# Node picks of an edge kernel: one bf16 product over three exact parts of a 21-node window, projections split in the preparation, three sum tables

**Profiler page.** One profiled execution on the slowest core, in us unless ns is written; L12 is line 12 of the kernel. 1 busy time (PEld: TensorE's weight loads), 2 busy tenths in 40 slices (PEclk: granted clock), 3 DMA queues, 4 the chain that ended last, 5 costly groups with the idle time before them and its releaser, 6 DMA issues. The chain is left out here.

```text
span 5210.6 us, 113198 instructions
## 1 busy us (share of the span) xinstructions
PE 4788.2 (92%) x33000; PEld 3572.2 (69%) x33000; DVE 4214.7 (81%) x15782; ACT 1933.3 (37%) x4190; POOL 4025.0 (77%) x2551
## 2 busy tenths in 40 slices
PE   5888899999999999999999999999999999999955
PEld 4566567777777777767777777777777777777633
DVE  6666788888888888888888888888888888888835
ACT  3455543434334333434333334343334332222212
POOL 3677777777777776778888888888888888888873
PEclk9999999999999999999999999999999999999977
DMA  9767765666566555566666666666666665555566
GB/s 331 167 126 124 125 128 106 109 107 110 99 118 110 107 105 104 105 114 112 110 109 114 109 111 107 122 117 111 113 111 112 105 116 88 86 91 88 82 126 231
DMA packets 927910, 621.22 MB, mean 119 GB/s; under 512 B 586089, under 2 KB 807274, under 8 KB 926771
## 3 DMA queue, kind: packets, MB, share of 16 engines
q1 hardware_dynamic: 465148, 477.31, 31.5%
q0 software_dynamic: 359184, 86.77, 27.5%
q10 hardware_dynamic: 102980, 49.90, 3.5%
HBM read 451.83 MB, written 161.80 MB: 118 GB/s over the span
## 5 line engine op out<-in xcount | busy, mean ns | idle before, releaser
L1278 POOL DMA_INDIRECT flow<-flow_sb,slot_u x2488 | 3938.0, 1583 | 1004.0 <-issue 668.0
L1221 ACT ACTIVATE hidden<-ps_h 128x512 f32<-128x512 f32 x782 | 467.1, 597 | 2156.2 <-PE ps_h L1174 2156.2
L1115 PE MATMUL ps_s<-tile_sb,hot 128*128 128x193 bf16 x11454 | 1196.9, 250 | 0.6 <-DVE hot L982 0.2
L982 DVE TENSOR_SCALAR hot<-count,offset 128x512 bf16<-128x512 uint16 (+1 forms) x3426 | 1077.9, 373 | 4.8
L1115 PEld LDWEIGHTS ps_s<-tile_sb,hot 128*128 128x128 bf16 x11454 | 1017.5, 101 | 86.7 <-issue 47.5
L1161 PE MATMUL ps_z<-w_second,hidden 128*128 128x128 f32 x6256 | 934.3, 294 | 0.0
L1161 PEld LDWEIGHTS ps_z<-w_second,hidden 128*128 128x128 f32 x6256 | 781.3, 196 | 181.2 <-issue 181.2
L1000 DVE SCALAR_TENSOR_TENSOR both<-ps_z,col 128x512 f32<-128x512 f32 x782 | 535.7, 685 | 435.0 <-PE ps_z L1161 433.9
L1183 PEld LDWEIGHTS ps_f<-message,same 128*128 128x128 f32 x4976 | 655.1, 192 | 301.7 <-issue 296.1
L1171 PE MATMUL ps_h<-maskedT,w_edge 128*128 128x512 f32 x1564 | 834.4, 616 | 0.0
L1174 PE MATMUL ps_h<-onehot,window 128*128 128x512 f32 x1564 | 802.3, 595 | 0.0
(11 more groups left out here) (123 smaller groups left out, 3337.8 us busy)
## 6 DMA issues: line engine op xcount, KB each, us to landing
keys_sb<-row_keys SPq DMA_DIRECT2D x622, 256.0 KB, 3.6
edges_sb<-in_edge_attr SPq DMA_DIRECT2D x782, 128.0 KB
window<-proj SPq DMA_DIRECT2D x782, 64.0 KB
order_sb<-order_keys SPq DMA_DIRECT2D x160, 256.0 KB
flow<-flow_sb,slot_u POOLq DMA_INDIRECT x2488
stash<-in_order ACTq DMA_DIRECT2D x160, 196.0 KB
tile_sb<-stash SPq DMA_DIRECT2D x80, 392.0 KB, 4.0
parts<-flow SPq DMA_DIRECT2D x56, 448.0 KB, 8.2
```

Source lines behind the costliest of these rows:

```text
L982: nc.vector.tensor_scalar(hot[:, u % HOT, 0:unit["width"]], keep["count"][:, 0:unit["width"]], offset[:, c % 2, at:at + 1], None, ALU.is_e ...
L1115: last = nc.tensor.matmul(ps_s[:, q % 3, side * SPAN:(side + 1) * SPAN], hot[:, u % HOT, b * P:(b + 1) * P], tile_sb[:, unit["lot"] % FIN, ...
L1221: act.activation(hidden[:, b % 2, :], ps_h[:], ACT.Relu).then_inc(hidden_made, 1)
L1278: pool.indirect_dma_start(out=tables[t], out_offset=bass.IndirectOffsetOnAxis(ap=slot_u[:, k % 4, t:t + 1], axis=0), in_=flow_sb[:, k % 4, ...
```

**Old kernel.**

- time, median of 3: 5215.34 us (5215.2 to 5220.03)
- profiled execution: its time, its span: 5212.39 us, 5210.6 us
- busy: PE, PEld, DVE, ACT, POOL: 92%, 69%, 81%, 37%, 77%
- mean granted TensorE clock: 0.971
- DMA over the span: 621.22 MB, mean 119 GB/s
- first, last indirect add issued: 160.27 us, 5095.17 us
- GpSimd idle ahead of its indirect adds, whole span: 1004.0 us, of it 668.0 us "issue"
- node phase, 5100 to 5210 us: 270 GB/s; tables read as 56 loads of 448.0 KB

**Computes.**

```python
def _L0_gnn_ref(x, edge_index, edge_attr, Wo1, bo1, Wo2, bo2, Wi1, bi1, Wi2, bi2, Wn1, bn1, Wn2, bn2):
    n_nodes = x.shape[0]
    row, col = (edge_index[0], edge_index[1])
    edge_in = jnp.concatenate([x[col], edge_attr], axis=1)
    out_mask = (row < col).astype(x.dtype)[:, None]
    in_mask = (row > col).astype(x.dtype)[:, None]
    flow_out = jax.ops.segment_sum(_mlp2(edge_in, Wo1, bo1, Wo2, bo2) * out_mask, row, num_segments=n_nodes)
    flow_in = jax.ops.segment_sum(_mlp2(edge_in, Wi1, bi1, Wi2, bi2) * in_mask, row, num_segments=n_nodes)
    flow = jnp.concatenate([flow_in, flow_out], axis=1)
    return _mlp2(flow, Wn1, bn1, Wn2, bn2)
edge_index = jnp.stack([src, dst])          # src, dst: 400000, in the order of dst
h = jnp.maximum(_layernorm(x, axis=-1), 0.0)
x = x + _L0_gnn_ref(h, edge_index, edge_attr_64, ...)
```

**Modification.**

- A projection is stored as three bf16 parts that add up to the f32 value (first part by ScalarE, rest by VectorE, second part by ScalarE, last part by GpSimd), 6 x 128 bf16 per node in place of 2 x 128 f32.
- The window is 21 nodes in place of 64: 126 rows of 128 bf16. The one-hot matrix is bf16, with three ones in a column, since row p stands for key p // 3; the pick is one bf16 product in place of one f32 product.
- Three sum tables in place of four; the four DMAs of a group take them in turn, so that a DMA waits for the one three before it. The node phase reads three tables, and GpSimd adds nothing there.
- The preparation is unrolled in Python, with the column transposes and masks of the edge lists interleaved into the projection steps, in PSUM banks of their own; VectorE makes a column that GpSimd made.
- The repair phase is changed to match.

The diff, cut to its core:

```diff
 HID = 128
 TILES = 4
 GROUP = TILES * P
-WINDOW = 64
+WINDOW = 21
+PICKS = 2 * 3 * WINDOW
 EPS = 1e-5
-EARLY = 36
-LATE = 12
+EARLY = 27
+LATE = 9
 CLEARING = 3
+TABLES = 3
 
 SPACING = (3, 4, 4, 5, 5)
...
-    proj = dram("proj", (sh.padded, 2 * HID))
+    proj = dram("proj", (sh.slots, PARTS * HID), BF16)
...
-    tables = [dram(f"flow{t}", (sh.slots + P, FEAT)) for t in range(TILES)]
+    tables = [dram(f"flow{t}", (sh.slots + P, FEAT)) for t in range(TABLES)]
...
-            def norm(turn):
-                for r in range(2):
-                    s = turn * 2 + r
-                    if not isinstance(turn, int) or (s + 1) * STEP > J // 2:
-                        pool.wait_ge(rstd_made, 2)
-                    nodes = bass.ds(s * STEP, STEP)
-                    if not isinstance(turn, int) or turn > 0:
-                        pool.wait_ge(hT_tr, s - 1)
-                    pool.tensor_tensor(normed[:, r, :, :], x_sb[:, nodes, :],
-                                       rstd[:, nodes].unsqueeze(2).to_broadcast([P, STEP, FEAT]),
-                                       ALU.mult).then_inc(normed_made, 1)
-            run_turns(pool, turns, norm)
-            for b in range(NB):
-                pool.wait_ge(slot_copied, b + 1)
-                groups = block_groups(b)
-                pool.tensor_scalar(cols[:, groups, C_REL], cols[:, groups, C_SLOT], spare[:, 0:1], None, ALU.subtract)
+            def norm(s):
+                if (s + 1) * STEP > J // 2:
+                    pool.wait_ge(rstd_made, 2)
+                if s >= 2:
+                    pool.wait_ge(hT_tr, s - 1)
+                pool.tensor_tensor(normed[:, s % 2, :, :], x_sb[:, nodes_of(s), :],
+                                   rstd[:, nodes_of(s)].unsqueeze(2).to_broadcast([P, STEP, FEAT]),
+                                   ALU.mult).then_inc(normed_made, 1)
+
+            def third(s):
+                pool.wait_ge(second_made, s + 1)
+                pool.tensor_tensor(proj_parts[:, s % 2, :, 2, :], proj_rest[:, s % 2, :, :],
+                                   proj_parts[:, s % 2, :, 1, :], ALU.subtract).then_inc(third_made, 1)
+            for s in range(steps + 2):
+                if s < steps:
+                    norm(s)
+                if s >= 2:
+                    third(s - 2)
...
-            def step(s, r, turn):
+            def first_part(s):
 
                 for part, tiles in enumerate((slice(0, FIRST), slice(FIRST, STEP))):
                     act.wait_ge(proj_done, 2 * s + part + 1)
-                    if part == 0 and (not isinstance(s, int) or s >= 2):
-                        act.wait_ge(proj_stored[r], turn * 16)
-                    act.activation(proj_sb[:, r, tiles, :].rearrange("p t n -> p (t n)"),
-                                   ps_proj[:, tiles.start * 2 * HID:tiles.stop * 2 * HID],
-                                   ACT.Copy).then_inc(proj_copied, 1)
-                act.wait_ge(proj_copied, 2 * s + 2)
-                lot = STEP * 2 * HID
-                act.dma_start(proj.rearrange("(p j) n -> p (j n)", j=J)[:, bass.ds(s * lot, lot)],
-                              proj_sb[:, r, :, :].rearrange("p t n -> p (t n)")).then_inc(proj_stored[r], 16)
-
-            def body(turn):
-                for r in range(2):
-                    s = turn * 2 + r
-                    if not isinstance(s, int) or s + 1 < steps:
-                        relu_nodes(s + 1, 1 - r)
-                    step(s, r, turn)
-            relu_nodes(0, 0)
-            run_turns(act, turns, body)
-
-            for b in range(NB):
+                    if part == 0 and s >= 2:
+                        act.wait_ge(proj_stored[s % 2], s // 2 * 16)
+                    act.activation(proj_parts[:, s % 2, 2 * tiles.start:2 * tiles.stop, 0, :],
+                                   ps_proj[:, tiles.start * 2 * HID:tiles.stop * 2 * HID]
+                                   .rearrange("p (m h) -> p m h", h=HID), ACT.Copy).then_inc(proj_copied, 1)
+
+            def second_part(s):
+                act.wait_ge(proj_rest_made, 2 * s + 2)
+                act.activation(proj_parts[:, s % 2, :, 1, :], proj_rest[:, s % 2, :, :],
+                               ACT.Copy).then_inc(second_made, 1)
+
+            def store(s):
+                act.wait_ge(third_made, s + 1)
+                lot = 2 * STEP * PARTS * HID
+                act.dma_start(proj.rearrange("(p m) n -> p (m n)", p=P)[:, s * lot:(s + 1) * lot],
+                              proj_parts[:, s % 2, :, :, :].rearrange("p m k h -> p (m k h)")
+                              ).then_inc(proj_stored[s % 2], 16)
+
...
+            square(0)
+            root(0)
+            square(1)
+            relu_nodes(0)
+            for s in range(steps):
+                if s + 1 < steps:
+                    relu_nodes(s + 1)
+                if s >= 2:
+                    store(s - 2)
+                first_part(s)
+                if s == 0:
+                    root(1)
+                if s >= 1:
+                    second_part(s - 1)
...
+            def rest_of(s):
+
+                for part, tiles in enumerate((slice(0, FIRST), slice(FIRST, STEP))):
+                    dve.wait_ge(proj_copied, 2 * s + part + 1)
+                    if part == 0 and s >= 2:
+                        dve.wait_ge(third_made, s - 1)
+                    m = slice(2 * tiles.start, 2 * tiles.stop)
+                    nc.vector.tensor_tensor(proj_rest[:, s % 2, m, :],
+                                            ps_proj[:, tiles.start * 2 * HID:tiles.stop * 2 * HID]
+                                            .rearrange("p (m h) -> p m h", h=HID),
+                                            proj_parts[:, s % 2, m, 0, :], ALU.subtract).then_inc(proj_rest_made, 1)
...
+            def slot_column(b):
+                groups = block_groups(b)
+                dve.wait_ge(col_tr, 2 * b + 1)
+                nc.vector.tensor_copy(cols[:, groups, C_SLOT], column_psum(2 * b))
+                nc.vector.tensor_scalar(cols[:, groups, C_REL], column_psum(2 * b), spare[:, 0:1], None,
+                                        ALU.subtract).then_inc(slot_copied, 1)
...
+            third_col = third_row[:].rearrange("p m k -> p (m k)")[:, 0:P]
+            link(nc.vector.tensor_tensor(third_col, third_col, ident[:], ALU.mult))
+            nc.vector.tensor_reduce(pid[:], third_col, AX_X, ALU.add)
...
         edges_sb = sb("edges_sb", [P, 4, TILES, FEAT])
         keys_sb = sb("keys_sb", [P, 4, 2, GROUP], U16)
-        window = sb("window", [P, 4, HID])
+        window = sb("window", [P, 4, HID], BF16)
...
-        onehot = sb("onehot", [P, 2, GROUP])
+        onehot = sb("onehot", [P, 2, GROUP], BF16)
...
-                    sp.dma_start(window[:, r, :],
-                                 proj[bass.ds(first, WINDOW), :].rearrange("n (d h) -> (n d) h", d=2)
-                                 ).then_inc(window_in[r], 16)
+                    sp.dma_start(window[0:PICKS, r, :],
+                                 proj.rearrange("(n d) c -> n (d c)", d=2)[bass.ds(first, WINDOW), :]
+                                 .rearrange("n (m h) -> (n m) h", h=HID)).then_inc(window_in[r], 16)
...
-                    nc.tensor.matmul(ps_h[:], window[:, b % 4, :], onehot[:, b % 2, :],
+                    nc.tensor.matmul(ps_h[:], window[0:PICKS, b % 4, :], onehot[0:PICKS, b % 2, :],
                                      start=False, stop=True).then_inc(first_done, 1)
...
                 for t in range(TILES):
-                    if k:
-                        pool.wait_ge(added[t], 16 * k)
+                    turn, c = divmod(TILES * k + t, TABLES)
+                    if turn:
+                        pool.wait_ge(added[c], 16 * turn)
                     pool.indirect_dma_start(
-                        out=tables[t],
+                        out=tables[c],
                         out_offset=bass.IndirectOffsetOnAxis(ap=slot_u[:, k % 4, t:t + 1], axis=0),
                         in_=flow_sb[:, k % 4, t, :], in_offset=None, compute_op=ALU.add,
-                    ).then_inc(added[t], 16)
-            for t in range(TILES):
-                pool.wait_ge(added[t], 16 * plan.n_scattered)
+                    ).then_inc(added[c], 16)
...
-        parts = sb("parts", [P, RING, TILES, LOT])
-        pairs = sb("pairs", [P, 2, 2, LOT])
+        parts = sb("parts", [P, RING, TABLES, LOT])
+        pairs = sb("pairs", [P, 2, LOT])
...
-        @block.gpsimd
-        def _(pool):
-            def back(turn, k):
-                s, r, r4 = turn * 4 + k, k % 2, k % RING
-                pool.wait_ge(parts_in[r4], (turn + 1) * (16 * TILES))
-                if not isinstance(s, int) or s >= 2:
-                    pool.wait_ge(flow_added, s - 1)
-                pool.tensor_tensor(pairs[:, r, 1, :], parts[:, r4, 2, :], parts[:, r4, 3, :],
-                                   ALU.add).then_inc(back_made, 1)
-            run_steps_of_four(pool, 0, back)
-
```

(162 more changed lines are left out.)

107 lines of the change are left out of this document (60 added, 47 removed).

**Outcome.** Change in run time: +0.73%.

| | before | after |
|---|---|---|
| time, median | 5216.33 us (5215.2 to 5220.03) | 5255.63 us (5249.64 to 5259.97) |
| ratio, 95% interval | | 1.0073 (1.0056 to 1.0091) |
| profiled execution: its time, its span | 5212.39, 5210.6 us | 5249.64, 5247.9 us |
| mean granted TensorE clock | 0.971 | 0.928 |

The change is slower by 0.7%; 4980 us was predicted, with 0.04 for slower.

What follows compares the result with a forecast made beforehand. The prediction took GpSimd's indirect adds and TensorE to bound the edge phase. Savings of 180 and 30 us (pick), 15 (node phase) and 10 (preparation) summed to 235 us, giving 4980 us, range 4930 to 5070 us.

Steps and rivals of the forecast that it cites:

- the cheaper pick: Edge phase: the pick falls from 1.03 us a group to 0.39 or less, saving 180 us plus 30 us until GpSimd is full.
- The preparation gains about 10 us: Preparation: clears of a table and masks move behind its loop and it takes on the splits, about 10 us gained.
- 180 us in the stages with one sorted group in four: Edge phase, one-in-four stages: the cheaper pick saves 0.7 us at each of 256 positions, 180 us, until GpSimd is full.
- The first stage, with one sorted group in three: Start of the edge phase: the cheaper pick saves 0.3 us at each of 100 positions, 30 us.
- GpSimd is full in the stages behind: Edge phase, one-in-five stretch and scattered tail: indirect adds at 1.88 us each fill GpSimd, so the pick gains nothing.
- A table fewer costs little: Edge phase: the awaited DMA is three issues back, 5.5 us, but an add lands in 3.3 us, so little is lost.
- The node phase gains 15 us: Node phase: it reads 6.3 MB less, up to 23 us at 270 GB/s, of which 15 us were taken.
- The forecast's own way to a slower end: Edge phase: if adds land only after 7 us under load, three tables allow one per 2.33 us, ending near 6060 us.

**Why the prediction was wrong.**

The kernel took 5255.6 us where 4980 us was forecast. The kernel got slower because of the preparation: it ends 130 us later, more than the edge phase and the node phase together gain (73 and 20 us). Against the forecast the preparation misses by 140 us (130 lost, 10 forecast as gained), the cheaper pick by 104 (106 gained when changed alone, 210 forecast) and three tables in place of four by 36 (forecast as next to nothing); the node phase came out 5 us better.

**"The preparation gains about 10 us": the step that failed.** The forecast counted what leaves the preparation and took on the splits into three bf16 parts without a price. The splits make one loop through GpSimd, TensorE, ScalarE and a store's landing, over two buffers. ScalarE's program had the second part of step s-1 behind the first part of step s. The first part of step s writes a buffer that the store of step s-2 must have left, so it waits for that store's landing. The store stands behind the ReLU of step s+1 in ScalarE's program, and the ReLU waits for a norm that stands behind GpSimd's last part of step s-2. So the last part (4.3 us), the norm (1.6), the turning by TensorE (1.7), the store to its landing (4.7), the first part (1.6) and the second part (1.8) run one after the other, 15.8 us a step by the unrounded times. From store to store it is 15.7 us on average over eleven steps, (229.79 - 56.73) / 11, where the kernel before takes 4.5 over twelve, (97.79 - 43.77) / 12, and in none of the three stretches of 50 us from 50 to 200 us is an engine busy more than 53%. With ScalarE's four blocks in another order, and the same work, the first edge work starts at 196.3 us in place of 264.8 and the kernel takes 5185.8 us, 0.6% faster than before: 69 of the 130 us were the order alone. With the splits left out it starts at 161.2 us (134.5 before) and takes 5155.4 us: 104 of the 130 us come with the splits, and 35 of them were still there in the better order. The other 27 us were not taken apart by a run of their own; the trace of that kernel shows steps of 10.3 us where the copies of the edge lists stand in the projection steps, and 5.3 us ahead of them. The trace of the kernel before would have priced GpSimd's part:

```profile
55.36 0.94 POOL L513 TENSOR_TENSOR normed<-x_kept,rstd 128x448 f32 x1 [1.63 <-PE ps_hT L722]
```

The norm does 448 elements a partition in 0.94 us, so an estimate for 1792 is 3.8 us; 3.6 to 4.4 us were measured in 12 of 14 steps, 6.7 and 7.0 us in the first two.

The Trainium skill (GPSIMD Engine Reference, Elementwise — side-by-side cycle accounting) gives 4497 ns for an f32 add of two tensors of 2048 elements, which makes an estimate of 3.9 us for 1792. The trace agrees in those 12 steps, for a subtraction with one bf16 input and a bf16 result.

**"180 us in the stages with one sorted group in four": half of it.** The pick fell to 390 ns as forecast, and the forecast let a position of these stages fall from 6.48 us to GpSimd's need, 5.7 to 5.8 us. It stopped at 6.12. The pick alone, on the kernel before, took 94 us there and 105 us in all (5112.1 us). With one of four adds left out these positions do not move (1549.5 and 1559.4 us): GpSimd is not their limit. TensorE is busy 93% there, where it was 96%, and waits for VectorE's masked tile 48.2 us of 700; that wait was 22.4 us of 700 in the kernel before. With 0.16 us less VectorE work a position, a position took 0.095 us less. The forecast took GpSimd, the fullest other engine, for the next limit, and GpSimd was not. The runs point to hand-offs between TensorE and VectorE; which of them sets the pace is not shown. The first stage, with one sorted group in three, gained 18 us of the 30 forecast (21 with the pick alone).

**"GpSimd is full in the stages behind": right.** No gain came there, and with three adds a group these stretches fell by 153 and 136 us.

**"A table fewer costs little": wrong.** One landing of 3.3 us stood for all. Three tables alone on the kernel before lose some 36 us in the edge phase. 24 of them lie where GpSimd is full, and its waits for landings grew there by 22 us (28.2 to 50.0); the other 12 are not traced to one wait. The median landing, 3.5 us, was near the forecast's; the tail was left out: 74 of 2484 land later than 5.3 us, about the time of three issues.

**"The node phase gains 15 us": right**, 19 to 20 us; it does not pay for the edge phase's loss, and three tables alone are slower by 0.26% (5228.8 us).

The forecast's own way to a slower end, landings of 7 us under load, named the missing fourth table, which cost some 36 us, and not the preparation, which made the kernel slower; a landing takes 3.5 us at the median.

**What to carry to other kernels.**

Work put on idle engines of a short stage is priced by following one item through every in-order program and every buffer back to its own start: the sum of that loop, not the busiest engine, can be the step. Here all engines and the DMA queues were about half busy or less, which can be a sign of such a loop, and changing the order of issue tested it without taking work away. When one engine is relieved, price the hand-offs among those left and not only the next fullest engine, and where a few buffers or tables taken in turn must cover a wait, size them by the tail of the landings, not by one.

**What the runs showed of the hardware.**

The granted TensorE clock fell as TensorE's work fell: from 0.971 to 0.928 over the span and from 0.99 to 0.95 in 2500 to 3300 us, where GpSimd sets the pace and TensorE's waits for the masked tile went from 23.6 to 62.2 us. In the stage with one sorted group in five the time at the lower level, 1.2 GHz, rose from 27 to 220 us. With one add in four left out it was 61 us and the stage was 153 us shorter, so here the lower clock goes with TensorE waiting on GpSimd's pace. In the loop of the preparation it costs time: the turning of seven tiles took 0.93 us at a granted clock of 1.00 in the kernel before, and 1.70 us at 0.50 in the kernel after, 0.8 us of the 15.8 us a step.

An indirect add of 128 rows of 256 bytes lands 3.5 us (median) after GpSimd starts it, 5.9 us at the 99th percentile, at a DMA share of some 0.6 in the kernel before. The Trainium skill (DMA: Bandwidth & Descriptors, Anatomy of one DMA — SWDGE (gpsimd) path) gives a fixed 2.0 us and a term by bytes, some 2.1 us for 32 KB as an estimate. The 3.5 us measured from GpSimd's start are longer, and the measurement decides; a tail is not named there.
